# The routing-weight multiply of a mixture-of-experts kernel, done by VectorE instead of GpSimd

**Trace summary.** The page is one execution under the profiler, slowest core; times in us unless marked ns, Lnnn a source line. Parts: engine busy times, 40 slices in busy tenths (PEclk is TensorE's granted clock), DMA queues, the critical chain, the costliest instruction groups (busy, mean ns, idle before and its releaser), DMA issues.

```text
span 285.4 us, 4477 instructions
## 1 busy us (share of the span) xinstructions
PE 280.4 (98%) x1270; PEld 233.5 (82%) x1270; DVE 168.7 (59%) x263; ACT 112.3 (39%) x221; POOL 109.1 (38%) x75
## 2 busy tenths in 40 slices
PE   7999999999999999999999999999999999999995
PEld 7988888888888888888888888888888888888884
DVE  1698666666555456665545566655545666555673
ACT  2768542344443223444432234444322344443340
POOL 2001395443343344433433444334334443343340
DMA  4831696544333444433344444423444443332203
GB/s 116 279 94 57 166 263 181 130 129 121 90 101 93 110 129 129 129 114 98 79 113 111 129 129 129 120 89 87 108 110 129 129 128 98 112 96 62 74 0 147
DMA packets 17968, 33.55 MB, mean 118 GB/s; under 512 B 2762, under 2 KB 8394, under 8 KB 17964
## 3 DMA queue, kind: packets, MB, share of 16 engines
q1 hardware_dynamic: 17772, 33.24, 41.8%
q0 software_dynamic: 48, 0.13, 0.2%
q10 hardware_dynamic: 144, 0.13, 0.1%
HBM read 32.18 MB, written 1.31 MB: 117 GB/s over the span
## 4 chain that ended last, share of the span: by engine, by line
PE 98%; POOL 0%; issue 0%; DVE 0%; DVEq 0%; POOLq 0%
PE gate_ps L668 11%; PE gate_ps L667 11%; PE gate_ps L666 10%; PE acc L668 10%; PE acc L667 10%; PE acc L666 10%; PE up_ps L667 10%; PE up_ps L666 10%; PE up_ps L668 10%; PE gate_ps L801 2%; PE acc L680 1%; PE up_ps L691 1%; PE acc L700 0%; PE acc L772 0%; PE acc L771 0%; PE acc L724 0%
## 5 line engine op out<-in xcount | busy, mean ns | idle before, releaser
L324 POOL TENSOR_TENSOR inter<-inter,route_bc 128x512 f32<-128x512 f32 x64 | 104.2, 1631 | 162.9 <-DVE inter L527 134.4
L533 DVE TENSOR_TENSOR inter_lo<-inter,inter_hi 128x512 fp32r<-128x512 f32 x64 | 75.3, 1180 | 0.2
L366 ACT ACTIVATE dp_hi<-dp_raw 128x256 fp32r<-128x256 f32 x32 | 13.3, 417 | 150.4 <-PE acc L668 150.4
L518 DVE TENSOR_TENSOR dp_lo<-dp_raw,dp_hi 128x256 fp32r<-128x256 f32 x32 | 14.5, 457 | 91.3 <-ACT dp_hi L366 91.3
L666 PE MATMUL gate_ps<-h_hi,gu_hi 128*128 128x512 f32 x128 | 50.0, 390 | 0.0
L666 PE MATMUL up_ps<-h_hi,gu_hi 128*128 128x512 f32 x128 | 49.9, 390 | 0.0
L668 PE MATMUL gate_ps<-h_hi,gu_lo 128*128 128x512 f32 x128 | 49.9, 390 | 0.0
L667 PE MATMUL gate_ps<-h_lo,gu_hi 128*128 128x512 f32 x128 | 49.9, 390 | 0.0
L667 PE MATMUL up_ps<-h_lo,gu_hi 128*128 128x512 f32 x128 | 49.9, 390 | 0.0
L666 PE MATMUL acc<-inter_hi,dp_hi 128*128 128x512 f32 x128 | 49.9, 390 | 0.0
L667 PE MATMUL acc<-inter_lo,dp_hi 128*128 128x512 f32 x128 | 49.9, 390 | 0.0
(11 more groups left out here) (84 smaller groups left out, 201.1 us busy)
## 6 DMA issues: line engine op xcount, KB each, us to landing
route_bc<-routing_dram SPq DMA_DIRECT2D x60, 256.0 KB, 3.8
gu_raw<-in_gu_w SPq DMA_DIRECT2D x32, 256.0 KB, 3.9
dp_raw<-in_dp_w SPq DMA_DIRECT2D x32, 128.0 KB, 2.0
xt_sb<-in_x_t SPq DMA_DIRECT2D x2, 512.0 KB, 5.2
x_sb<-in_x SPq DMA_DIRECT2D x2, 512.0 KB, 4.0
route_bc<-routing_dram SPq DMA_DIRECT2D x8, 128.0 KB, 2.9
out_t<-out_sb SPq DMA_DIRECT2D x3, 256.0 KB, 2.0
routing_dram<-route_t SPq DMA_DIRECT2D x2, 130.0 KB
```

What stands on the lines that cost most here:

```text
L324: pool.tensor_tensor(inter[:, j, :], inter[:, j, :], route_bc[:, s, half * HALF:(half + 1) * HALF], ALU.mult).then_inc(weighted, 1)
L366: act.activation(dp_hi[:, s, :], dp_raw[:, s, :], ACT.Copy).then_inc(dp_hi_ready, 1)
L518: dve.tensor_tensor(dp_lo[:, s, :], dp_raw[:, s, :], dp_hi[:, s, :].bitcast(f32), ALU.subtract).then_inc(dp_ready, 1)
L533: dve.tensor_tensor(inter_lo[:, j, :], inter[:, j, :], inter_hi[:, j, :].bitcast(f32), ALU.subtract).then_inc(inter_ready, 1)
```

**Starting point.**

| | before |
|---|---|
| time, median of 3 runs | 286.92 us |
| profiled execution, its own time | 286.89 us |
| span of that execution, first to last instruction | 285.4 us |
| TensorE matmul busy | 280.4 us, 98% |
| VectorE busy | 168.7 us, 59% |
| ScalarE busy | 112.3 us, 39% |
| GpSimd busy | 109.1 us, 38% |
| mean granted TensorE clock | 1.000 |
| routing multiply on GpSimd, 64 of 128x512 | mean 1631 ns |
| inter_lo subtraction on VectorE, 64 of 128x512 | mean 1180 ns |
| gate product on VectorE, 64 of 128x512 | mean 687 ns |
| only wait listed for TensorE | 1.7 us, at the start |

**Computes.**

```python
w = weights[conditions]
h = einsum('bct,bcd->bdt', x, w)            # 1024 tokens of 256
logits = h @ gate_w.T
topv, topi = top_k(logits, 8)
W = zeros((N, 64)).at[arange(N)[:, None], topi].set(softmax(topv))
gate, up = split(einsum('nh,eih->nei', h, gu_w))   # 64 experts, inner 64
inter_w = silu(gate) * up * W[:, :, None]
out = einsum('nei,ehi->nh', inter_w, dp_w)
out = out + sigmoid(h @ sh_gate1_w.T) * ((silu(h @ sh_gate_w.T) * (h @ sh_up_w.T)) @ sh_down_w.T)
return x + out
```

**Patch.** From iteration 1 on, VectorE multiplies `inter` by `route_bc`, at the end of its unit's work after `inter_split`, and waits for the routing row itself. GpSimd does the four units of iteration 0 and the two halves of the shared expert. The two counts have semaphores of their own, and SyncE's refills and ScalarE's copies wait on the one that applies.

```diff
-            def refill_route(i, s):
-                sp.wait_ge(weighted, i * 4 + (2 * s + 2))
+            def refill_route(i, s, first=False):
+                if first:
+                    sp.wait_ge(weighted_first, 2 * s + 2)
+                else:
+                    sp.wait_ge(weighted, i * 4 + (2 * s - 2))
                 load_route(i * 2 + (s + 2), s, slice(0, TOKENS), route_in[s])
...
-            def weight(i, j, first):
+            def weight(j):
                 s, half = j // 2, j % 2
-                pool.wait_ge(gated, i * 4 + (j + 1))
-                if first:
-                    pool.wait_ge(route_first_in[s][half], 32)
-                elif half == 0:
-                    pool.wait_ge(route_in[s], i * 32)
+                pool.wait_ge(gated, j + 1)
+                pool.wait_ge(route_first_in[s][half], 32)
                 pool.tensor_tensor(inter[:, j, :], inter[:, j, :],
                                    route_bc[:, s, half * HALF:(half + 1) * HALF], ALU.mult
-                                   ).then_inc(weighted, 1)
+                                   ).then_inc(weighted_first, 1)
...
-            with pool.Fori(1, PAIRS // 2) as i:
-                for j in range(SLOTS):
-                    weight(i, j, False)
...
             def inter_split(i, j, first):
-                act.wait_ge(weighted, i * 4 + (j + 1))
-                if not first:
+                if first:
+                    act.wait_ge(weighted_first, j + 1)
+                else:
+                    act.wait_ge(weighted, i * 4 + (j - 3))
                     act.wait_ge(down_done, i * 4 + (j - 3))
...
+            def weight(i, j):
+                dve.wait_ge(gated, i * 4 + (j + 1))
+                if j % 2 == 0:
+                    dve.wait_ge(route_in[j // 2], i * 32)
+                n = slice(j % 2 * HALF, (j % 2 + 1) * HALF)
+                dve.tensor_tensor(inter[:, j, :], inter[:, j, :], route_bc[:, j // 2, n], ALU.mult
+                                  ).then_inc(weighted, 1)
...
                     inter_split(i - 1, j - LAG + SLOTS)
+                weight(i, j)
                 if j % 2 == 1:
                     split_dp(i, j // 2)
```

More of the change, by code:

```diff
@@ L165, in adaln_moe_kernel @@
         gated = sem("gated")
+        weighted_first = sem("weighted_first")
         weighted = sem("weighted")
@@ L276, in refill_dp @@
                 load_dp(i * 2 + (s + 3), 1 - s)
-            refill_route(0, 0)
+            refill_route(0, 0, True)
             refill_gu(0, 0)
@@ L281, in _ @@
             load_xt(1)
-            refill_route(0, 1)
+            refill_route(0, 1, True)
             refill_gu(0, 1)
@@ L314, in _ @@
             pool.memset(issued[:, :], 0.0).then_inc(gather_issued, 1)
-            def weight(i, j, first):
+            def weight(j):
                 s, half = j // 2, j % 2
-                pool.wait_ge(gated, i * 4 + (j + 1))
-                if first:
-                    pool.wait_ge(route_first_in[s][half], 32)
-                elif half == 0:
-                    pool.wait_ge(route_in[s], i * 32)
+                pool.wait_ge(gated, j + 1)
+                pool.wait_ge(route_first_in[s][half], 32)
                 pool.tensor_tensor(inter[:, j, :], inter[:, j, :],
                                    route_bc[:, s, half * HALF:(half + 1) * HALF], ALU.mult
-                                   ).then_inc(weighted, 1)
+                                   ).then_inc(weighted_first, 1)
             for j in range(SLOTS):
-                weight(0, j, True)
+                weight(j)
             pool.wait_ge(sh_route_in, 16)
```

**Estimate beforehand.** TensorE was taken to bound the kernel, without idle time to win back a wait: 286.9 us plus a 1.7 us wait at the hand-over gave 288.6 us, 8 times in 10 between 287.2 and 289.3.

**Outcome.** Run time stayed within half a per cent, up by 0.45%.

The kernel after the change took 288.34 us (median of 6 runs, 288.05 to 288.65); the kernel before took 286.97 us in 6 runs (286.73 to 287.32). The ratio is 1.0045, 95% interval 1.0035 to 1.0055: slower by 1.37 us, and clear of the noise. The profiled execution after took 288.05 us, 1.16 us above the profiled one before (286.89 us); its span is 286.2 us.

The account below looks back on a forecast made before the run.

Parts of the forecast that it names:

- TensorE is the bound, so nothing saved elsewhere counts: Whole kernel: TensorE holds 98% of the chain of waits, so nothing GpSimd or VectorE saves shortens it; faster 0.03.
- No wait in the steady loop, as what VectorE gets back pays for what it takes on: Steady loop: one more 128x512 pass per unit on VectorE about equals what losing GpSimd as neighbour returns; TensorE never waits.
- The hand-over costs: the row is late, and GpSimd's multiply for the shared expert stretches VectorE's: First unit of second iteration: row lands about 39.9 us, multiply ends 41.9, gate product 42.6, wanted at 40.74 us.
- TensorE's wait, forecast at 1.9 us and counted as 1.7: Before the gate matmuls due at 40.74 us: 1.9 us, counted as 1.7 as GpSimd may run earlier or let VectorE between.
- VectorE ends about 0.55 us behind GpSimd: At the hand-over: VectorE's multiply ends 0.55 us after GpSimd's second, as an earlier inter_lo subtraction did beside GpSimd's multiply.
- The case for no change: Hand-over: row near 39.4 us, VectorE between GpSimd's multiplies, gate product ends 41.1, 0.4 us lost, 287.3 us; within 0.2%: 0.24.

**Why the prediction was right, and what it mis-sized.**

The forecast was 288.6 us, between 287.2 and 289.3, slower with a chance of 0.73; the kernel took 288.34 us against 286.97 us (ratio 1.0045, interval 1.0035 to 1.0055).

**The main cause of the outcome.** The kernel is 1.37 us slower because TensorE waits once, at about 41 us, for VectorE's gate product of the second unit of iteration 1. That product now stands in VectorE's queue behind the moved multiply, which waits until 39.38 us for its routing row and then takes 1.73 us beside GpSimd's multiplies. TensorE's gate matmuls start at 41.76 us where 40.65 us was due: 1.11 us, plus 0.12 us behind the gap, 1.23 us of the 1.37 us (interval 1.00 to 1.58 us). With the multiply merely put behind the gate product in VectorE's order the kernel took 286.87 us, and with iteration 1 given back to GpSimd 286.91 us: the whole loss gone in both, against 286.91 us for the kernel before measured beside them.

**"TensorE is the bound, so nothing saved elsewhere counts": held.** GpSimd's busy time fell from 109.1 to 10.5 us and the end did not come earlier. TensorE runs 222 matmuls in 50 us of the loop in both traces.

**"No wait in the steady loop, as what VectorE gets back pays for what it takes on": held.** Its busy time rose from 168.7 to 170.7 us. The inter_lo subtraction, which reads two tiles of SBUF, fell from a mean of 1180 to 697 ns once GpSimd was silent, while the gate product, which reads one of its two tiles from PSUM, stayed at 687 and 683 ns. The Trainium skill, page "SBUF — State Buffer", section "Who interferes with whom", states that a VectorE instruction with two SBUF inputs contends with a GpSimd instruction that reads SBUF, that the ports they share are an exclusive lock and the order of issue decides who blocks, and that a VectorE instruction with at most one SBUF input outside the 2-port modes does not contend. The traces agree, in these four means and in the 1.73 us of the blocked multiply against 0.69 us with GpSimd's two multiplies moved away.

**"The hand-over costs: the row is late, and GpSimd's multiply for the shared expert stretches VectorE's": held, in both steps.** With GpSimd's two multiplies moved out of the way and the row as late as ever the kernel took 287.25 us, 1.09 us less; with the row fetched earlier and GpSimd in place it took 286.98 us. Neither alone makes the loss.

**The mis-sized term: TensorE's wait, forecast at 1.9 us and counted as 1.7, was 1.11 us.** Two inputs of it were off. The row was put at 39.9 us by the longest landing seen, 4.3 us; it let the multiply start at 39.38 us. GpSimd's pair was taken to end at 41.36 us, as in the trace before; it ended at 40.55 us. Of these 0.81 us, 0.35 us are an earlier start (38.03 against 38.38 us): GpSimd's multiplies ahead of the pair began at 33.38 us instead of 33.72 us, released by their own row, and as their first one also releases the late row, that row was issued 0.34 us earlier too. The other 0.46 us go with what VectorE was doing. In the trace before, this subtraction was under way when the pair began at 38.38 us, and the first of the pair took 1.72 us:

```profile
38.00 0.96 DVE L533 TENSOR_TENSOR inter_lo<-inter,inter_hi 128x512 fp32r<-128x512 f32 x1
```

In the trace after VectorE was idle at both starts, and each took 1.28 us. The six traces of the kernels before and after and of the four beside them hold twelve of these multiplies: the five that began while a VectorE instruction with two SBUF inputs was under way took 1.72 to 1.73 us, the other seven 1.28 to 1.29 us. The forecast took the pair over from a trace in which VectorE still had that subtraction to do. The rule "VectorE ends about 0.55 us behind GpSimd" was right: 0.56 us.

**The case for no change**, in which the row lands near 39.4 us and VectorE slips in between GpSimd's two multiplies for a wait of 0.4 us, had its condition met but not its outcome. The multiply began at 39.38 us, but GpSimd's second multiply had begun at 39.3 us, less than 0.1 us ahead, and VectorE ended behind that one. With GpSimd as in the trace before, where the second began at 40.1 us, a start at 39.38 us would have fallen into the first: the case that the forecast put at 287.3 us. So the row was earlier than forecast, and GpSimd was earlier still; that these two misses, which share the 0.34 us, made up for each other is luck. With the row fetched earlier this case did come about: VectorE began at 38.73 us, ended 0.55 us behind GpSimd's first multiply, and TensorE lost 0.28 us. In the kernel after, none of the six executions (288.05 to 288.65 us) came near 287.3 us.

**Not in the forecast:** VectorE also waits 2.60 us for the second row of iteration 1, until 47.64 us. It costs nothing: the gate product behind it ends at 48.93 us, and the gate matmuls that wait for it begin at 50.09 us, straight behind the matmuls before them.

**What to carry to other kernels.**

An operation that moves to another in-order engine brings its wait along, and everything behind it in that queue inherits the wait. Ask of the first iteration, where the data have not yet run ahead, what stands behind the moved wait and when the bound engine needs it; here one change of order, the urgent product first, gave all of the loss back (286.87 us against 288.34 us). Relief for engines that do not bound the kernel was worth nothing by itself here: 98.6 us less work on GpSimd brought no time.

**What the runs showed of the hardware that was not expected.**

A short gap cost TensorE slightly more than its length: after the 1.1 us delay the first matmul is listed at 0.50 us and the next starts 0.34 us after it, not 0.23, and the following ones 0.23 to 0.24 us apart, at a granted clock of 1.00 throughout. Added up it is 0.12 us to the last matmul. The same 0.50 us and 0.34 us stand behind the 0.28 us gap of the kernel with the row fetched early. What makes the restart slow was not tested.

A transfer issued earlier did not land as much earlier: 1.9 us at the issue became 0.65 us at the multiply, with 4.5 to 5.2 us from issue to landing instead of 3.6 to 4.1 us. Why it took longer was not tested.

VectorE holds GpSimd up as well as the other way round. GpSimd's 64x512 multiply took 1.28 to 1.29 us the seven times when VectorE was idle at its start, and 1.72 to 1.73 us the five times when a VectorE instruction with two SBUF inputs was under way.
